# A graph-attention layer with layer norm: order of projections, scores and attentions, load stage and value bias restructured

## The edit

In the load stage q and k of the first group take each chunk together, q into the rotating banks, k into the score banks; up to three narrow dummy matmuls stand between the three parts of the first q chunk; the low part of x moves from GpSimd to VectorE, and the first k is copied out by VectorE. The first chunk of x is loaded in two halves. The value bias is transposed on VectorE, written to a line in DRAM and read back to all partitions. Scores and attentions are done two pairs at a time, each pair in half of a bank, with products between; attentions move to rotating banks. Diagonal blocks are copied by ScalarE, the others by four DMAs. The residual is loaded behind the fourth score. The last tile's deviation is a square root and a reciprocal, and its second half is scaled and stored by ScalarE. The orders of all engines are new.

```diff
-    SB = 3
+    SB = 4
+    OB = 2
     BANKS = 4
     LAST = PAIRS - 1
-    WARM_UP = 4
-    PIECES = 8
+    WARM_UP = 9
+    WARM_UP_COLS = 104
+    RAMP_COLS = 160
+    HALF = D // 2
...
+        def score_buffers(g):
+            flat = x_raw[:, g].rearrange("p c n -> p (c n)").rearrange("p (s h k) -> p s h k", s=2, h=HEADS)
+            return [flat[:, i] for i in range(2)]
+
+        scores = score_buffers(1) + score_buffers(0)
...
+        BANK_TURNS = [
+            [("q", 0), ("k", 4), ("q", 6), ("v", 1), ("v", 3), ("a", 1), ("o", 3), ("v", 7), ("o", 5)],
+            [("q", 1), ("k", 5), ("k", 6), ("k", 7), ("a", 0), ("a", 1), ("o", 2), ("a", 2), ("a", 3), ("o", 7)],
+            [("q", 2), ("q", 4), ("q", 7), ("a", 0), ("o", 1), ("v", 5), ("a", 2), ("a", 3), ("o", 8)],
+            [("q", 3), ("q", 5), ("v", 0), ("v", 2), ("o", 0), ("v", 4), ("v", 6), ("o", 4), ("o", 6)]]
...
+        def ps_oT(p):
+            low, high = banks_of(("a", p // 2))
+            return ps_r[:, low:high + 1, pair_half(p)].rearrange("p b (c q) -> p c b q", c=CH)
+
+        def ps_scores(p):
+            return ps_s[:, :, pair_half(p)].rearrange("p r (c k) -> p r c k", c=CH)
...
             def transpose_across(p):
 
                 sp.wait_ge(blocksT_ready, p + 1)
                 wait(sp, attended, p - 1)
                 for b in range(2):
-                    for qh in range(2):
-                        for kh in range(2):
-                            src, dst = b * NODES + qh * DH, b * NODES + kh * DH
-                            sp.dma_start(probsT[p % 2][dst:dst + DH, qh], blocksT[p % 2][src:src + DH, kh]
-                                         ).then_inc(probsT_in[p % 2], 16)
...
+            for g in range(HG):
+                sp.dma_start(x_raw[:, 0, 0, g * HOST_GN:(g + 1) * HOST_GN], xT[:, g, 0, :]
+                             ).then_inc(x0_first_in[g], 16)
+            load_weight("k", Wk, 0)
+            load_x_first(1)
+            for c in range(1, CH):
+                load_weight("q", Wq, c)
+                load_weight("k", Wk, c)
+                if c + 1 < CH:
+                    load_x_first(c + 1)
+            sp.dma_start(biases[:, :3 * CH], bias_cols.rearrange("p n c -> p (n c)")).then_inc(biases_in, 16)
...
+            sp.wait_ge(biasesT_ready, 1)
+            for i in range(P // DH):
+                sp.dma_start(bv_line.ap().rearrange("(c i q) -> i c q", c=CH, q=DH)[i],
+                             biasesT[i * DH + 2 * CH:i * DH + 3 * CH, :]).then_inc(bv_line_in, 16)
+            sp.wait_ge(scores_done, 4)
+            sp.wait_ge(bv_line_in, 16 * P // DH)
+            sp.dma_start(bv_rows[:], bv_line.ap().partition_broadcast(P)).then_inc(bv_in, 16)
...
-            def diagonal_of_value_bias():
-
-                pool.wait_ge(biases_in, 16)
-                nc.gpsimd.affine_select(
-                    out=bv_diag.rearrange("p (c m) -> p c m", c=CH), in_=bv_col.unsqueeze(2).to_broadcast([P, CH, P]),
-                    pattern=[[0, CH], [1, P]], compare_op=ALU.is_equal, fill=0.0, base=0,
-                    channel_multiplier=-1).then_inc(diag_ready, 1)
-
-            def split_lo(g, c):
-
-                pool.wait_ge(x_hi_ready, g * CH + c + 1)
-                nc.gpsimd.tensor_tensor(x_lo[:, g, c, :], x_raw[:, g, c, :], x_hi[:, g, c, :].bitcast(F32),
-                                        ALU.subtract).then_inc(x_lo_ready, 1)
...
+            def copy_diagonal(p):
+
+                if p == 0:
+                    act.wait_ge(w_lo_ready["k"], CH)
+                act.wait_ge(blocksT_ready, p + 1)
+                wait(act, attended, p - 1)
+                for b in range(2):
+                    for h in range(2):
+                        nc.scalar.copy(probsT[p % 2][quadrant(b, h), h], blocksT[p % 2][quadrant(b, h), h]
+                                       ).then_inc(diag_copied, 1)
+
             def attention_hi(p):
-                act.wait_ge(attended, p + 1)
-
-                wait(act, projected, p - 1)
-                nc.scalar.copy(oT_hi[:, p % 2], ps_oT).then_inc(oT_hi_ready, 1)
+                act.wait_ge(attended, group_end(p))
+
+                wait(act, projected, p - OB + 1)
+                nc.scalar.copy(oT_hi[:, p % OB], ps_oT(p)).then_inc(oT_hi_ready, 1)
...
+            def bring_in_square_root():
+                act.wait_ge(consts_ready, 3)
+                nc.scalar.activation(last_std[:, 1:2], eps_col[:], ACT.Sqrt).then_inc(sqrt_warm, 1)
+
+            def last_deviation():
+                act.wait_ge(mean_var_ready, 1)
+                nc.scalar.activation(last_std[:, 0:1], mean_var[:, 1:2], ACT.Sqrt, bias=eps_col[:]
+                                     ).then_inc(std_ready, 1)
+
+            def scale_and_store_last_second_half():
+                cols = out_parts(LAST)[1]
+                act.wait_ge(last_centred, 1)
+                act.wait_ge(last_rstd_ready, 1)
+                nc.scalar.activation(resid[:, LAST, cols], resid[:, LAST, cols], ACT.Identity,
+                                     scale=rstd[:, LAST:]).then_inc(last_scaled, 1)
+                act.wait_ge(last_scaled, 1)
+                act.dma_start(out_v[LAST * P:(LAST + 1) * P, cols], resid[:, LAST, cols]).then_inc(stored, 16)
...
+            def split_lo(g, c):
+
+                dve.wait_ge(x_hi_ready, x_hi_count(g, c))
+                nc.vector.tensor_tensor(x_lo[:, g, c, :], x_raw[:, g, c, :], x_hi[:, g, c, :].bitcast(F32),
+                                        ALU.subtract).then_inc(x_lo_ready, 1)
...
+            def first_k_to_sbuf(m):
+                dve.wait_ge(k_done, m + 1)
+                nc.vector.tensor_scalar(kT[:, 0, m, :], ps_s[:, m, :], bk_col[:, m:m + 1], None,
+                                        ALU.add).then_inc(k_first_out, 1)
...
+            def normalise_last_first_half():
+                cols = out_parts(LAST)[0]
+                dve.wait_ge(std_ready, 1)
+                nc.vector.reciprocal(rstd[:, LAST:], last_std[:, 0:1]).then_inc(last_rstd_ready, 1)
+                dve.wait_ge(last_rstd_ready, 1)
+                nc.vector.tensor_scalar(resid[:, LAST, cols], resid[:, LAST, cols], mean_var[:, 0:1],
+                                        rstd[:, LAST:], ALU.subtract, ALU.mult).then_inc(last_normed, 1)
...
+            def project_first(n, ps, c):
+
+                def breathe():
+                    if (n, c) == ("q", 0):
+                        nc.tensor.matmul(ps_s[:1, CH - 1, :RAMP_COLS], nc.const_aps.tensor(0.0, [P, 1]),
+                                         nc.const_aps.tensor(0.0, [P, RAMP_COLS]), start=True, stop=True)
+
+                parts = len(in_parts(n, c))
+                pe.wait_ge(x_hi_ready, x_hi_count(0, c))
                 for m in range(CH):
-                    pe.wait_ge(w_hi_ready["q"], hi_count("q", c) - parts + 1 + m * parts // CH)
-                    nc.tensor.matmul(ps_p[m][:], w_hi["q"][:, c, m * P:(m + 1) * P], x_hi[:, 0, c, :],
+                    pe.wait_ge(w_hi_ready[n], hi_count(n, c) - parts + 1 + m * parts // CH)
+                    nc.tensor.matmul(ps[:, m, :], w_hi[n][:, c, m * P:(m + 1) * P], x_hi[:, 0, c, :],
                                      start=c == 0, stop=False)
+                breathe()
                 pe.wait_ge(x_lo_ready, c + 1)
                 for m in range(CH):
-                    nc.tensor.matmul(ps_p[m][:], w_hi["q"][:, c, m * P:(m + 1) * P], x_lo[:, 0, c, :],
+                    nc.tensor.matmul(ps[:, m, :], w_hi[n][:, c, m * P:(m + 1) * P], x_lo[:, 0, c, :],
                                      start=False, stop=False)
-                pe.wait_ge(w_lo_ready["q"], c + 1)
+                breathe()
+                pe.wait_ge(w_lo_ready[n], c + 1)
                 for m in range(CH):
-                    last = nc.tensor.matmul(ps_p[m][:], w_lo["q"][:, c, m * P:(m + 1) * P], x_hi[:, 0, c, :],
-                                            start=False, stop=c == CH - 1)
-                    if c == CH - 1:
-                        last.then_inc(qk_done, 1)
-
-            def value_bias_rows():
-
-                pe.wait_ge(diag_ready, 1)
-                nc.tensor.matmul(ps_s[:, 0, :], nc.const_aps.tensor(1.0, [P, P]), bv_diag, start=True,
-                                 stop=True).then_inc(bv_done, 1)
-
-            def project_first_k(m):
-                if m == 0:
-                    pe.wait_ge(bv_ready, 1)
+                    nc.tensor.matmul(ps[:, m, :], w_lo[n][:, c, m * P:(m + 1) * P], x_hi[:, 0, c, :],
+                                     start=False, stop=False)
+                breathe()
+
+            def finish_first(n, ps, done):
+
+                c = CH - 1
+                pe.wait_ge(x_lo_ready, CH)
+                pe.wait_ge(w_lo_ready[n], CH)
+                for m in range(CH):
+                    cols = slice(m * P, (m + 1) * P)
+                    split_matmul(ps[:, m, :], (w_hi[n][:, c, cols], w_lo[n][:, c, cols]),
```

(264 more changed lines are left out.)

311 lines of the change are left out of this document (144 added, 167 removed), and 4 rows, old and new, of the table TURNS.

## The computation

```python
def _layernorm(x, axis=-1, eps=1e-05):
    m = jnp.mean(x, axis=axis, keepdims=True)
    v = jnp.var(x, axis=axis, keepdims=True)
    return (x - m) / jnp.sqrt(v + eps)
...
# x (128, 64, 512) fp32, mask = adj (128, 64, 64) int32, 16 heads of 32
q = heads(x @ Wq + bq)
k = heads(x @ Wk + bk)
v = heads(x @ Wv + bv)
scores = jnp.einsum('bhqd,bhkd->bhqk', q, k) * scale
scores = jnp.where(mask[:, None] == 0, -jnp.inf, scores)
attn = jax.nn.softmax(scores, axis=-1)
out = jnp.einsum('bhqk,bhkd->bhqd', attn, v)
out = out.transpose(0, 2, 1, 3).reshape(b, s, D_MODEL)
x = _layernorm(x + out @ Wo + bo, axis=-1)
```

## The kernel as it stood

| | us |
|---|---|
| time, median of 3 (lowest, highest) | 131.46 (131.43, 132.63) |
| span of the profiled execution, slowest core | 130.3 |
| spans of the eight cores | 126.5 to 130.3 |
| TensorE matmul busy | 114.3 (88%) |
| VectorE busy | 76.9 (59%) |
| GpSimd busy | 62.9 (48%) |
| ScalarE busy | 46.7 (36%) |
| TensorE waits for the attention copy of ScalarE | 1.1 |

### Its profile

The page is one execution under the profiler, slowest core; times in us unless marked ns, Lnnn a source line. Parts: engine busy times, 40 slices in busy tenths (PEclk is TensorE's granted clock), DMA queues, the critical chain, the costliest instruction groups (busy, mean ns, idle before and its releaser), DMA issues.

```text
span 130.3 us, 3323 instructions; the slowest of 8 cores (126.5 to 130.3 us)
## 1 busy us (share of the span) xinstructions
PE 114.3 (88%) x1430; PEld 87.4 (67%) x1430; DVE 76.9 (59%) x100; ACT 46.7 (36%) x75; POOL 62.9 (48%) x67
## 2 busy tenths in 40 slices
PE   7555999999959999999999999999999995499640
PEld 2114678888747787788778777877877883477630
DVE  0066419006997892993865386688877975323362
ACT  2210082589730055213832007233254056122620
POOL 0028054059920589999780034727687546303310
PEclk9999999999999999999999999999999999779998
DMA  2989899999400000043223441204302444443222
GB/s 46 243 232 328 193 364 287 242 320 299 187 0 0 5 0 5 19 101 84 65 57 86 101 103 45 80 8 106 113 33 86 101 101 104 141 102 106 80 80 80
DMA packets 10527, 15.43 MB, mean 118 GB/s; under 512 B 1808, under 2 KB 4368, under 8 KB 10512
## 3 DMA queue, kind: packets, MB, share of 16 engines
q1 hardware_dynamic: 10080, 14.95, 40.5%
q10 hardware_dynamic: 432, 0.27, 0.8%
HBM read 8.92 MB, written 2.10 MB: 85 GB/s over the span
## 4 chain that ended last, share of the span: by engine, by line
PE 62%; DVE 8%; DMA 7%; SPq 7%; issue 4%; ACT 4%; POOL 4%; ACTq 1%; POOLq 0%; DVEq 0%
PE ps_p L679 11%; PE ps_p L680 10%; PE ps_p L681 10%; SPq L228 7%; DMA biases<-in_bias_cols 5%; PE ps_s L753 5%; DVE wv_lo L512 5%; PE ps_p L787 4%; PE ps_p L693 4%; PE ps_s L770 3%; PE ps_p L697 3%; PE ps_p L788 3%; PE ps_p L791 3%; DMA w_stage<-w_stage 2%; PE ps_p L689 2%
## 5 line engine op out<-in xcount | busy, mean ns | idle before, releaser
L288 POOL TENSOR_TENSOR x_lo<-x_raw,x_hi 128x512 fp32r<-128x512 f32 x8 | 11.5, 1453 | 12.2 <-ACT x_hi L395 12.2
L294 POOL TENSOR_TENSOR x_raw<-x_raw,row_max 128x1024 f32<-128x1024 f32 x5 | 9.5, 1906 | 11.8 <-DVE row_max L546 11.8
L787 PE MATMUL ps_p<-wo_hi,oT_hi 128*128 128x512 f32 (+1 forms) x36 | 14.2, 401 | 1.1 <-ACT oT_hi L425 1.1
L679 PE MATMUL ps_p<-wv_hi,x_hi 128*128 128x512 f32 x32 | 13.1, 408 | 1.4 <-DVE wv_lo L512 1.4
L788 PE MATMUL ps_p<-wo_lo,oT_hi 128*128 128x512 f32 (+1 forms) x36 | 13.5, 381 | 0.0
L680 PE MATMUL ps_p<-wv_lo,x_hi 128*128 128x512 f32 x32 | 12.5, 392 | 0.0
L681 PE MATMUL ps_p<-wv_hi,x_lo 128*128 128x512 f32 x32 | 12.5, 390 | 0.0
L310 POOL TENSOR_TENSOR resid<-resid,bo_rows 128x512 f32<-128x512 f32 x8 | 11.1, 1404 | 0.0
L512 DVE TENSOR_TENSOR wv_lo<-w_stage,wv_hi 128x512 fp32r<-128x512 f32 x4 | 6.7, 1722 | 7.4 <-ACT wv_hi L399 7.4
L301 POOL TENSOR_TENSOR x_raw<-x_raw,row_inv 128x1024 f32<-128x1024 f32 x5 | 9.5, 1905 | 1.7 <-DVE row_inv L552 1.7
L770 PE MATMUL ps_s<-w_stage,v_sb 64*32 64x64 f32 x512 | 7.3, 235 | 3.1 <-DMA w_stage<-w_stage 3.1
(11 more groups left out here) (77 smaller groups left out, 263.9 us busy)
## 6 DMA issues: line engine op xcount, KB each, us to landing
w_stage<-w_stage SPq DMA_DIRECT2D x64, 64.0 KB, 2.0
x_raw<-in_xT SPq DMA_DIRECT2D x8, 256.0 KB, 7.9
resid<-in_x SPq DMA_DIRECT2D x4, 512.0 KB, 9.6
out<-resid SPq DMA_DIRECT2D x7, 256.0 KB, 2.3
w_stage<-in_Wk SPq DMA_DIRECT2D x4, 256.0 KB, 9.6
w_stage<-in_Wv SPq DMA_DIRECT2D x4, 256.0 KB, 7.4
x_raw<-in_Wo SPq DMA_DIRECT2D x4, 256.0 KB, 6.2
w_stage<-in_Wq SPq DMA_DIRECT2D x3, 256.0 KB, 8.4
```

Source lines behind the costliest of these rows:

```text
L288: nc.gpsimd.tensor_tensor(x_lo[:, g, c, :], x_raw[:, g, c, :], x_hi[:, g, c, :].bitcast(F32), ALU.subtract).then_inc(x_lo_ready, 1)
L294: nc.gpsimd.tensor_tensor(scores[p % SB], scores[p % SB], row_max[:, p % SB, :].unsqueeze(2).to_broadcast([P, HEADS, NODES]), ALU.subtract ...
L679: nc.tensor.matmul(dst, l_hi, r_hi, start=c == 0, stop=False)
L787: nc.tensor.matmul(bank, hi[:, c], w_hi["o"][:, c, cols], start=c == 0, stop=False)
```

## Forecast, written ahead of the run

TensorE was taken to bound the kernel, busy 114.3 of 130.3 us. Savings of 3.0, 1.4, 3.1, 1.5, 1.1, 1.4 and 1.0 gave 117.8; adding 1.5 and 1.1 gave 120.4 us, 80% between 117.3 and 125.0.

## On the chip

The edit saved 9.8% of the run time.

The kernel after takes 119.22 us (118.32 to 120.21, 6 runs), the one before 131.81 us (6 runs): a ratio of 0.9016, 95% interval 0.8968 to 0.9065. The profiled execution spans 116.9 us on its slowest core, 13.4 us less than before. In some executions one die is about a per cent slower than the other; all ratios here are of the other executions alone, and so can differ a little from the quotient of two medians.

What follows compares the result with a forecast made beforehand.

Steps and rivals of the forecast that it cites:

- Opening: First low-part product and value bias product: 2.5 + 1.7 us taken off, about 1.2 put back for thin dummies; 3.0 less.
- One of the three reasons given for it: First low-part product waits for bias load, its diagonal and a 1.67 us GpSimd subtraction; VectorE takes 0.77 us undisturbed.
- Middle: Value weight's low part: 1.4 us wait goes; changes from small to large products fall from fifteen to eight, 1.4 us less.
- Last attentions: Transposed probabilities: 3.1 us wait goes, half-rate products behind it about 1.5, and the 1.1 us wait for the attention copy.
- Tail: End of the kernel: square root moves to ScalarE and two queues store, 1.0 us less.
- New waits: Paired scores and attentions: pairing lets banks and copies wait for two pairs, 1.5 us added.
- the 1.1 assumed: Whole kernel: 1.1 us added for measured time over span.
- The way to slower: VectorE's added work starves TensorE in the opening, clock halves, paired banks stall later: 134 us; slower given 0.04.

## Looking back

### Why the prediction was right, and which of its terms were not

The prediction was 120.4 us (117.3 to 125.0), faster with a chance of 0.93; measured were 119.22 us. The main cause is as it said: TensorE works through one nearly unbroken row of products that set the end before, and the change closes the gaps in that row and cuts its overhead. That the number came so close is partly luck: two terms missed by as much in opposite directions, and one cost that it added did not come. TensorE's first q product begins at 5.85 us in both kernels; the last group of products begins at 124.62 before and at 110.84 us after, 13.8 us of gain for the same products. 4.4 us come from the opening, 3.7 from the middle, 5.7 from the last attentions, and the tail gives 0.4 back.

- **Opening, predicted 3.0 us, measured 4.4.** The wait behind the bias and the value bias product went as said, and the dummies took 1.34 us where it had put 1.2. TensorE was free for the low part 3.3 us earlier instead of 2.5 (at 7.92 instead of 11.21 us; the low part itself was ready at 7.38), and the size missed the clock: before, a 3.0 us pause at 8.2 us was followed by two groups of four products at the pace of 1.2 GHz, 2.08 and 1.71 us; after, TensorE does not pause, and they take 1.88 and 1.12 us, 0.8 less. So 3.3 + 1.7 - 1.3 + 0.8 make the 4.4. With the bias diagonal moved behind the first two subtractions, and the value bias product behind the third q chunk, the kernel before became 2% faster (ratio 0.980, interval 0.973 to 0.988), with its late waits about unchanged.
- **One of the three reasons given for it was wrong.** The prediction named the bias load, the diagonal built from it, and the slow subtraction on GpSimd, which it wanted on VectorE. With the subtraction back on GpSimd the kernel after took 120.20 against 120.24 us, so the engine did not matter. What made it late was the diagonal that stood ahead of it and waited for a 6.9 us bias load.
- **Middle, predicted 1.4 + 1.4 us (the second over the whole span), measured 3.7.** The wait for the value weight (1.4) is gone. Six changes from small to large products instead of eleven, at 0.20 us, give 1.0, and twelve blocks take 9.2 instead of 10.0 us when done in pairs. The remaining 0.5 us is not placed. With seven pairs taken apart the kernel took 121.73 against 120.24 us: pairing is worth 1.5 us.
- **Last attentions, predicted 3.1 + 1.5 + 1.1 us, measured 5.7, but not all of it by these terms.** The wait for transposed probabilities fell from 3.15 to 0.36 us, the 1.14 us wait for the attention copy is gone, and nothing there runs at 1.2 GHz any more (before, twelve products took 3.8 us where such twelve take 2.9, and the attention ahead of them 1.18 instead of 0.86 us). These make 5.1 us. Two changes from small to large products fewer give another 0.4.
- **What the prediction did not see: this part works only as a whole.** It credited the halved DMA issues (the blocks on the diagonal are copied by ScalarE, so that a pair needs four DMAs instead of eight) almost by themselves. The kernel after with eight DMAs per pair took 131.5 us, ratio 0.995, so nearly all of the gain was gone: two pairs then queue sixteen issues of 0.6 us, TensorE waits 8.6 us in three places, and products behind two of them run at half clock. And the kernel before with four DMAs and the copies on ScalarE became 5% slower (ratio 1.053): an attention there waits until the one before is copied out, up to 6.1 us, and that copy stands behind those very block copies. That is for the one order of ScalarE that was tried. Between the two attentions of a pair, no copy stands. The last of these DMAs in the chain of waits takes 2.0 us to land with four and with eight of them per pair, so in the kernel after the saving is in the issues. (The Trainium skill, "DMA: Bandwidth & Descriptors", section "Anatomy of one DMA", gives about 2.0 us fixed cost plus bytes over 436 GB/s for GpSimd's queue; for 64 KB that makes an estimate of 2.15 us, and the 2.0 us here, from SyncE's queue, agree.)
- **Tail, predicted 1.0 us less, measured 0.4 more.** This step failed. The square root replaced GpSimd's power, but it went into ScalarE's order behind the norm of tile 6: the variance was ready at 112.65, the root began at 113.45 us. From the variance to the norm of the last tile it took 1.3 us, and 0.9 before. The second store queue did not make up for that. What the prediction left out is the table that ScalarE has to load for a square root: 1.28 us at 109.18 us, ahead of the squares of tile 6, which began 0.9 us after their mean was ready. That delay went on to the norm of tile 6 and explains the 0.8 us by the times in the trace; no run placed the load elsewhere.
- **New waits, predicted 1.5 us, measured about none:** only 0.4 us at the last attention, already counted above. Of the terms, the missed tail (1.4) cancels the larger opening (1.4); the waits that did not come (1.5) and the larger middle (0.9) leave the span at 116.9 us where the sum had 119.3. Measured time lay 2.3 us above the span instead of the 1.1 assumed, which brings the two within 1.2 us.
- **The way to slower did not come.** It was that VectorE, with more to do, starves TensorE in the opening. VectorE's busy time is 77.1 us against 76.9, though it has thirteen instructions more: without GpSimd subtracting beside it, its subtraction for the value weight takes 687 ns instead of 1722, and with GpSimd's subtractions back it takes 1132 again.

The prediction put 1.2 us for the three dummy matmuls in the first chunk. They were a plain loss: without them the kernel took 118.07 instead of 120.24 us.

### What to carry to other kernels

When one engine is busy nine tenths of the span, list its gaps and its slow stretches, add them up, and ask of each new order which gaps it closes; here that sum stood at 119.3 us beside a span of 116.9, its errors partly cancelling. Before crediting one part of a restructuring, look for the wait that takes its place in the old order: the same four copies on ScalarE cost 5% among single attentions, in the order tried, and the pairs need them to gain anything. Before giving an engine a new function, look where its table is loaded, and what stands behind that load. And when a part is moved to another engine, look first at what stood ahead of it in its old queue.

### What the runs showed of the hardware

- The first large product (128x512) after a block of 64-column ones takes 0.43 instead of 0.23 us in the chain, and seven more such changes cost 1.5 us of measured time.
- On one chip the kernel with its pairs taken apart had a granted clock of 0.81 between 20 and 30 us, with TensorE busy throughout: neither 1.2 nor 2.4 GHz. By 35 to 40 us it was 1.00 again, with TensorE as busy. Three other kernels on that chip, two of them variants of the kernel before, had 0.81 in the same 10 us. It took 125.2 us there and 121.7 us on a chip that granted 1.00 in that stretch. The Trainium skill, "TensorE: Matmul & The Clock Gate", Part 1, tells of a peak-current limiter that takes a whole die to 13/16 (0.81) of the clock; the value agrees, and why only that one chip showed it, no run here says. Variants must be read beside the kernel on the same chip.
- Thin dummies to hold the clock cost more than they brought: 1.3 to 1.6 us in the chain, 2.2 us of measured time; the full clock came no later without them.
- Which clock the opening gets differs from core to core in one execution of the kernel after. In its profile, core 2 and core 7 both begin the first q product at 4.95 us. The first four products take 2.08 us on core 2 and 1.20 us on core 7, the first k product begins at 11.74 and at 9.50 us, and the spans are 116.5 and 114.0 us. What decides this no run shows.
